# One transformer layer in one kernel: a run of products, a group's key transposes and three first expert products take other places in TensorE's order

## The chip, the cores and the metric

One core of a Trainium2 chip runs the whole program. The metric is the device time of an execution in microseconds (us); the profiler's span runs from the first to the last instruction of one execution.

## The reference

Four sequences of 512 tokens, width 64, pass a token stage, an attention stage and a layer of eight experts. Cut to what matters here:

```python
def attn(x):                                  # x: layer norm of the token stage's h, (4, 512, 64)
    content, values = x @ mc_w + mc_b, x @ ve_w + ve_b
    ao = (gelu(concat(x, pp) @ hop_w1 + hop_b1) @ hop_w2 + hop_b2).reshape(B, L, H, P + 1)
    center = tanh(ao[..., :P]) * pi           # width, weights: from the last column and the deltas
    # queries: sums over 5 window deltas of cos/sin(pos + center + 0.1 * delta), weighted
    key_ph = tanh(x @ cpe_w + cpe_b) * pi
    gate = sigmoid(gelu(x @ sg_w1 + sg_b1) @ sg_w2 + sg_b2)
    ctx = cumsum(x @ kce_w + kce_b) / pos
    st_ph = tanh(gelu(concat(x, ctx) @ ksk_w1 + ksk_b1) @ ksk_w2 + ksk_b2) * pi
    # causal sums: pos phases * content read by the queries, storage phases * gated values read by the keys
    return x + layer_norm(mh_out + kv_ret) @ out_w + out_b

def ffn(x):                                   # x: layer norm of h after attention
    _, idx = top_k(x @ Wg + bg, 2)
    mask = one_hot(idx, 8).sum(-2)
    h = gelu(einsum('td,edh->teh', x, W1) + b1)
    return einsum('ted,te->td', einsum('teh,ehd->ted', h, W2) + b2, mask)
```

## The kernel before

The four sequences are worked in two groups of two (`g` 0 and 1); a group's 1024 tokens lie in eight tiles of 128 rows. Each engine has its own program, and each program is made of the same six stages: T (token), P (project), Q (queries), C (chunks), W (weights) and X (experts), one generator per stage and group. The string `ORDER` names a stage and a group at each place; `follow` advances that generator by one `yield`. So all engines follow one hand-written order, each runs its own part of a step in program order, and semaphores set the rest.

Where a step of one engine's stage holds nothing, it only yields. SP issues its loads at the start and its stores from the end of each output; it does not follow ORDER. POOL's stages C and X are only yields.

What the change touches:

- *Projection of group 1 on TensorE* (`project`, L718 on): transposes of x (L728); the position part of the hop product (L761); `joint(c, i)` for tile rows c = 0 and 1, each a bias product (L735) and a product of 128x320 (L737) that holds content, values and key phases, into banks 3 and 0 in turn; `hop_and_gate` (L742, L745); `last_joints`, which repeats `joint` for c = 2 and 3 and first waits until ScalarE has copied the bank before out of the way (L453, `vk_set`); a yield; `storage` (L750, L752). Next come 27 fillers, then the products on the hop activation (L787) and on the gate (L791). In ORDER, one step of C for group 0 stands at that yield: the transposes of its keys (L843).
- *Fillers* (`spin_products`, L624): products of a constant bf16 tile into a bank that nobody reads, as many as the program says between two waits.
- *Stage X of group 0*: layer norm of h3 on ScalarE and VectorE; transposes of x2 (L954) and gate scores (L963); x split into a high and a low part (`xhl`) and transposed to `xp1` (L975, cast by ScalarE at L583); VectorE's choice of two experts, which writes flags as rows beside the low part (L1479 to L1497); transposes of low part and flags to `xp2` (L995, cast at L588); then for each expert a first product of `w1hi` with `xp1` (L1014) and a second of `w1lo` with `xp2` (L1015) into the same bank, GELU on ScalarE (L608) and the way back (L1030). The banks of the hidden rows go round 0, 1, 3.
- *Stage Q of group 1*, between those steps: on ScalarE eight scalings of the stored key phases (L509), an arctangent (L512), a rounding by adding a large number (L518), sines; on VectorE the argument of the arctangent (L1340), sums (L1362), the rounding's other half (L1368), the query products and sums (L1376 to L1387).
- *Stage C of group 1*: transposes of keys into banks 4 and 5 (L843), copied by ScalarE (L542); transposes of queries (L860), copied (L547); scores into banks 4 and 5 (L871, L876), masked by VectorE (L1401); states and outputs.

Of the kernel before, what the change touches and what calls it, by code (L numbers as in the profile page):

```python
# [45 lines left out]
P = 128  # L46
# [11 lines left out]
C1 = 6.28125  # L58
# [25 lines left out]
         "C0 P1 C0 P1 C0 Q1 C0 Q1 C0 Q1 C0 C0 X0 X0 Q1 X0 C1 Q1 Q1 X0 Q1 X0 X0 X0 X0 Q1 X0 C1 C1 X0 C1 X0 C1 "  # L84
# [21 lines left out]
def tower(nc, ids, dist, mask, early, folded, late, ffn, mrows, out):  # L106
# [4 lines left out]
    with ExitStack() as ctx:  # L111
# [156 lines left out]
        hid_bank = (0, 1, 3)  # L268
        ksk_bank = (2, 6)
# [28 lines left out]
        def pair(t, c):  # L298
            return t[:, c, :, :].rearrange("p f d -> p (f d)")

# [103 lines left out]
        def _(act):  # L404
# [82 lines left out]
            def queries(g):  # L487
# [17 lines left out]
                if g:  # L505
                    act.wait_ge(S["k_feat"], 2 * g + 1)
                    act.wait_ge(S["gcr_set"], 2)
                    for t in range(8):
                        ins = nc.scalar.mul(feat[:, g, 0, t, D:P], feat[:, g, 0, t, D:P], gcr[:, g, t:t + 1])  # L509
                    ins.then_inc(S["stored_q"], 1)  # L510
                act.wait_ge(S["at_arg"], g + 1)
                nc.scalar.activation(wscr[:, 3], wscr[:, 2], ACT.Arctan).then_inc(S["at_set"], 1)  # L512
# [60 lines left out]
            def experts(g):  # L573
# [26 lines left out]
                for n in range(19):  # L600
                    if n == 10:
                        copy_y(0)
                    if n < 16:
                        at = 16 * g + n
                        act.wait_ge(S["hid_mm"], at + 1)
                        if at >= HB:
                            act.wait_ge(S["y_mm"], (at - HB) // 2 + 1)
                        nc.scalar.activation(hid[:, at % HB], bank[hid_bank[at % 3]][:, :], ACT.Gelu).then_inc(S["hid_set"], 1)  # L608
                    if n == 18 and g == 0:
                        copy_y(1)  # L610
                    yield
# [7 lines left out]
        def _(pe):  # L619
# [98 lines left out]
            def project(g):  # L718
                pe.wait_ge(late_in, 16)
                if g:  # L720
                    pe.wait_ge(S["center_set"], 1)
                    spin_products(10, 2)
# [43 lines left out]
                if g:  # L766
                    hop_and_gate()
                    last_joints()
                    yield
                    pe.wait_ge(S["h1_norm"], NG)  # L770
                    storage()
                    pe.wait_ge(S["h_mean_set"], NG)
                    spin_products(4, 7)
                    pe.wait_ge(S["phi_set"], 1)
                    spin_products(5, 7)
                    pe.wait_ge(S["th_sum"], 2)
                    spin_products(5, 7)
                    pe.wait_ge(S["th_set"], 2)
                    spin_products(6, 7)
                    pe.wait_ge(S["cos_set"], 1)  # L780
                    spin_products(3, 7)
                    pe.wait_ge(S["cos_set"], 2)
                    spin_products(4, 7)
# [46 lines left out]
            def chunks(g):  # L830
# [33 lines left out]
                def scores(c):  # L864
                    at = g * NC + c
                    pe.wait_ge(S["qtr_set"], 2 * g + c // 2 + 1)
                    pe.wait_ge(S["ktr_set"], 2 * g + 2)
                    if c:
                        pe.wait_ge(S["s_masked"], 2 * at - 1)
# [73 lines left out]
            def experts(g):  # L943
# [33 lines left out]
                yield  # L977
                if g == 0:
                    spin_products(3, 2)
                    pe.wait_ge(S["at_arg"], 2)  # L980
                    spin_products(6, 2)
                    pe.wait_ge(S["phi_set"], 2)
# [4 lines left out]
                    spin_products(6, 2)  # L987
                    pe.wait_ge(S["first_best"], 1)
# [15 lines left out]
                def hidden(n):  # L1004
# [3 lines left out]
                    if n == E or (n == 1 and g == 0):  # L1008
# [3 lines left out]
                    o = bank[hid_bank[(16 * g + n) % 3]][:, :]  # L1012
                    toks = slice(k * 512, (k + 1) * 512)
                    nc.tensor.matmul(o, w1hi[:, e * HID:(e + 1) * HID], xp1[g][:, toks], start=True, stop=False)  # L1014
# [598 lines left out]
```

## Time and profile before

| | us |
|---|---|
| median of 2 runs | 163.51 (163.37 to 163.65) |
| profiled execution | 163.58 |
| its span | 161.9 |
| TensorE busy | 149.8 (93%) |
| TensorE weight loads busy | 85.0 |
| VectorE busy | 113.6 (70%) |
| ScalarE busy | 83.5 (52%) |

TensorE's busy time counts the fillers: 126 of them, 31.4 us. They are work for nobody, so a high share of TensorE does not say that TensorE is late. In the timelines below, "PE" is TensorE, "PEld" its weight loads, "ACT" ScalarE, "DVE" VectorE. In a timeline an instruction's time includes what overlaps with the next one; in the chain of work that ended last each piece counts only what it adds.

### The profile page before, as it was taken

Reading aid. Unit: us, or ns where it says so; the run is one execution under the profiler, and the core shown is the slowest. Engines: PE = TensorE matmul, PEld = TensorE weight load, DVE = VectorE, ACT = ScalarE, POOL = GpSimd, SP = SyncE. Lnnn points to the kernel's source line nnn. Section 1 sums busy time; section 2 is a strip of 40 time slices with the busy share of each in tenths; the row PEclk is TensorE's granted clock in tenths of the full one; section 3 lists DMA queues with packets and bytes.
Section 4 is the critical chain, followed back from the end, with each engine's and each line's share of the span. In section 5 each row is a group of like instructions: output and inputs, shape, how many; then the busy total and the mean of one; then the engine's idle time right before and its main releaser. Section 6 shows DMA issues by size and latency. Waiting matters only on the chain.

```text
span 161.9 us, 2380 instructions
## 1 busy us (share of the span) xinstructions
PE 149.8 (93%) x816; PEld 85.0 (53%) x816; DVE 113.6 (70%) x339; ACT 83.5 (52%) x149; POOL 8.9 (6%) x38
## 2 busy tenths in 40 slices
PE   5899999979997999989999779999999999899991
PEld 1383375336693425467876337475576454553621
DVE  6999969978689888997598896893352888040202
ACT  3001153378568926973549368975215465744621
POOL 5311400050000000000000000000000000000000
PEclk9999999999999999999999999999999999999998
DMA  4899970400000000000000000000000000002011
GB/s 118 291 431 422 421 300 6 130 0 0 0 0 0 6 0 0 0 2 0 4 0 0 0 4 0 0 0 2 4 0 0 0 4 0 0 13 52 3 32 32
DMA packets 3779, 9.21 MB, mean 57 GB/s; under 512 B 2356, under 2 KB 2484, under 8 KB 3256
## 3 DMA queue, kind: packets, MB, share of 16 engines
q1 hardware_dynamic: 3768, 9.08, 15.4%
q8 instruction: 6, 0.10, 0.2%
q14 instruction: 5, 0.04, 0.1%
HBM read 8.55 MB, written 0.52 MB: 56 GB/s over the span
## 4 chain that ended last, share of the span: by engine, by line
PE 57%; DVE 33%; issue 5%; ACT 3%; POOL 0%; DVEq 0%; POOLq 0%
PE bank L1030 10%; PE bank L1014 6%; PE bank L624 5%; PE bank L1015 5%; PE bank L680 3%; DVE dist_sb L1155 2%; PE bank L658 2%; DVE invpos L1105 2%; PE bank L871 2%; DVE rs_v L1101 2%; PE bank L737 1%; DVE dist_sb L1314 1%; PE bank L637 1%; PE bank L975 1%; PE bank L801 1%
## 5 line engine op out<-in xcount | busy, mean ns | idle before, releaser
L624 PE MATMUL bank<-spin 128*128 128x512 bf16 x126 | 31.4, 393 | 2.9 <-POOL spin L340 2.0
L608 ACT ACTIVATE hid<-bank 128x512 f32<-128x512 f32 x32 | 17.8, 602 | 19.3 <-PE bank L1015 19.3
L624 PEld LDWEIGHTS bank<-spin 128*128 128x128 bf16 x126 | 12.1, 101 | 18.3 <-issue 4.1
L1030 PE MATMUL bank<-hid,ffn_sb 128*64 128x512 f32 x64 | 16.4, 612 | 0.0
L1014 PE MATMUL bank<-xp,w1hi 128*128 128x512 f32 x32 | 14.6, 457 | 0.4 <-ACT xp L588 0.4
L1507 DVE TENSOR_TENSOR h<-bank,h 128x256 f32<-128x256 f32 (+1 forms) x5 | 1.8, 366 | 18.2 <-PE bank L1041 12.3
L1015 PE MATMUL bank<-xp,w1lo 128*128 128x512 f32 x32 | 12.6, 395 | 0.0
L1401 DVE TENSOR_TENSOR dist_sb<-bank,fold_sb 128x256 f32<-128x256 f32 x16 | 6.0, 418 | 7.9 <-PE bank L876 7.3
L1014 PEld LDWEIGHTS bank<-xp,w1hi 128*128 128x128 f32 x32 | 6.0, 188 | 7.5 <-ACT hid L608 3.8
L680 PE MATMUL bank<-dist_sb,neigh 128*64 128x512 f32 x32 | 9.4, 709 | 0.0
L1155 DVE TENSOR_TENSOR dist_sb<-dist_sb,mask_in 128x1024 f32<-128x1024 f32 x8 | 9.2, 1217 | 0.0
L409 ACT COPY neigh<-bank 128x512 f32<-128x512 f32 x2 | 1.2, 585 | 11.6 <-PE bank L658 11.6
L1030 PEld LDWEIGHTS bank<-hid,ffn_sb 128*64 128x64 f32 x64 | 3.4, 135 | 6.3 <-issue 3.6
L680 PEld LDWEIGHTS bank<-dist_sb,neigh 128*64 128x64 f32 x32 | 3.1, 165 | 6.2 <-issue 5.2
L1015 PEld LDWEIGHTS bank<-xp,w1lo 128*128 128x128 f32 x32 | 6.1, 189 | 0.5
L871 PE MATMUL bank<-dist_sb 64*128 64x256 f32 x16 | 5.6, 428 | 0.5 <-ACT dist_sb L547 0.5
L737 PE MATMUL bank<-fold_sb,proj 128*128 128x320 f32 x16 | 5.8, 465 | 0.0
L658 PEld LDWEIGHTS bank<-tables,onehot 100*128 100x128 f32 x32 | 5.4, 261 | 0.8 <-DVE tables L1126 0.8
L1101 DVE TENSOR_REDUCE rs_v<-sq 128x8 f32<-128x520 f32 x6 | 4.1, 690 | 2.3 <-ACT sq L422 1.7
L876 PE MATMUL bank<-dist_sb 64*128 64x128 f32 x32 | 5.7, 297 | 0.0
L658 PE MATMUL bank<-tables,onehot 100*128 100x64 f32 x32 | 5.6, 348 | 0.0
L417 ACT COPY thn<-bank 128x512 f32<-128x512 f32 x2 | 1.2, 585 | 7.7 <-PE bank L680 7.7
(275 smaller groups left out, 307.8 us busy)
## 6 DMA issues: line engine op xcount, KB each, us to landing
dist_sb<-in_dist SPq DMA_DIRECT2D x4, 1024.0 KB, 11.5
mask_in<-in_mask SPq DMA_DIRECT2D x2, 512.0 KB, 8.4
fold_sb<-in_folded SPq DMA_DIRECT2D x1, 998.0 KB, 11.2
ffn_sb<-in_ffn SPq DMA_DIRECT2D x1, 816.0 KB, 17.9
late_sb<-in_late SPq DMA_DIRECT2D x1, 728.5 KB, 16.4
mask_in<-in_mrows SPq DMA_DIRECT2D x1, 512.0 KB, 3.4
out<-h SPq DMA_DIRECT2D x8, 64.0 KB, 1.7
early_sb<-in_early SPq DMA_DIRECT2D x1, 167.0 KB, 2.4
```

Source lines behind the costliest of these rows:

```text
L608: nc.scalar.activation(hid[:, at % HB], bank[hid_bank[at % 3]][:, :], ACT.Gelu).then_inc(S["hid_set"], 1)
L624: nc.tensor.matmul(bank[i][:, :], spin[:, 0:P], spin[:, :], start=True, stop=True)
L658: mm = nc.tensor.matmul(b3(5 if g == 0 else 7)[:, t], onehot[:, at:at + P], tables[:, D:2 * D], start=True, stop=True)
L680: mm = nc.tensor.matmul(rows(f), neigh[:, b, j], dist_sb[:, b, j], start=False, stop=(j == NC - 1), skip_group_check=True)
L737: nc.tensor.matmul(bank[i][:, 0:VK], x_t[:, c * P:(c + 1) * P], K["vk_bd"], start=(g == 0), stop=True).then_inc(S["vk_mm"], 1)
L871: nc.tensor.matmul(bank[4][:, 0:2 * P], k_t[lo, c, 0], q_t[lo, c].rearrange("p f i -> p (f i)"), start=True, stop=True).then_inc(S["s_mm"], 1)
L1014: nc.tensor.matmul(o, w1hi[:, e * HID:(e + 1) * HID], xp1[g][:, toks], start=True, stop=False)
L1015: nc.tensor.matmul(o, w1lo[:, e * HID:(e + 1) * HID], xp2[g][:, toks], start=False, stop=True).then_inc(S["hid_mm"], 1)
L1030: mm = nc.tensor.matmul(bank[2][j * D:(j + 1) * D, :], K["e_w2"][:, (e + j) * D:(e + j + 1) * D], hid[:, (at + j) % HB], start=False, stop ...
L1101: link(nc.vector.tensor_reduce(rs_v[:, 0:8], squares[:, :, :], AX_X, ALU.add))
L1155: nc.vector.tensor_tensor(dist_sb[:, b, rows], dist_sb[:, b, rows], mask_sb[:, b, rows], ALU.mult).then_inc(S["dist_masked"], 1)
L1401: nc.vector.tensor_tensor(s_m[:, c % 2, k], bank[4 + k][:, 0:2 * P].rearrange("p (f l) -> p f l", f=2), tri2, ALU.mult).then_inc(S["s_mask ...
```

## The change

Edits of order and of three banks; nothing is computed otherwise.

1. In the projection of group 1, `last_joints` stands ahead of the yield and `hop_and_gate` behind it. So the four key and value products follow each other, then come group 0's key transposes, then hop and gate. The fillers ahead of x become 14 (10), and those behind the last cosine 7 (4).
2. In ORDER, C1's first step stands behind the first step of X0 and no longer behind its third: group 1's key transposes follow the transposes of x2, with their copies on ScalarE.
3. ScalarE does two of the eight scalings ahead of the arctangent, six behind it.
4. The first products of experts 0, 1 and 2 are issued between the fillers ahead of the flags, into banks 4, 5 and 3; three fillers go. The second products for these experts follow in their old place. The wait for the second half of `xp2` moves from expert 1 to expert 4, and scores of group 1 wait until ScalarE has read banks 4 and 5.

```diff
@@ -81,7 +81,7 @@
 
 
 ORDER = ("T0 T0 T0 T0 T1 T1 T0 T0 T1 T0 T1 P0 P0 T1 P0 T1 Q0 P0 T1 W0 P0 Q0 P1 Q0 P1 Q0 C0 Q0 Q0 P1 Q0 Q0 P1 C0 "
-         "C0 P1 C0 P1 C0 Q1 C0 Q1 C0 Q1 C0 C0 X0 X0 Q1 X0 C1 Q1 Q1 X0 Q1 X0 X0 X0 X0 Q1 X0 C1 C1 X0 C1 X0 C1 "
+         "C0 P1 C0 P1 C0 Q1 C0 Q1 C0 Q1 C0 C0 X0 C1 X0 Q1 X0 Q1 Q1 X0 Q1 X0 X0 X0 X0 Q1 X0 C1 C1 X0 C1 X0 C1 "
          "X0 C1 X0 C1 X0 C1 X0 C1 X0 X1 X0 X0 X1 X0 X0 X1 X0 X0 X1 X0 X0 X1 X1 X1 X1 X1 X0 X1 X1 X1 X1 X1 X1 "
          "X1 X1 X1 X1 X1 X1 X1 X1 X1 X1").split()
 
@@ -266,6 +266,7 @@
             hid_mm hid_set y_base b2_hi b2_lo y_mm y_copied yt_mm y_set""".split()
         S = {n: sem(n) for n in names}
         hid_bank = (0, 1, 3)
+        first_bank = (4, 5, 3)
         ksk_bank = (2, 6)
         x_bank = (0, 4)
         turn_bank = (6, 4)
@@ -297,6 +298,9 @@
 
         def pair(t, c):
             return t[:, c, :, :].rearrange("p f d -> p (f d)")
+
+        def hid_rows(at):
+            return bank[first_bank[at] if at < 3 else hid_bank[at % 3]][:, :]
 
         def flat(t):
             return t.rearrange("p a b -> p (a b)")
@@ -505,11 +509,14 @@
                 if g:
                     act.wait_ge(S["k_feat"], 2 * g + 1)
                     act.wait_ge(S["gcr_set"], 2)
-                    for t in range(8):
+                    for t in range(2):
+                        nc.scalar.mul(feat[:, g, 0, t, D:P], feat[:, g, 0, t, D:P], gcr[:, g, t:t + 1])
+                act.wait_ge(S["at_arg"], g + 1)
+                nc.scalar.activation(wscr[:, 3], wscr[:, 2], ACT.Arctan).then_inc(S["at_set"], 1)
+                if g:
+                    for t in range(2, 8):
                         ins = nc.scalar.mul(feat[:, g, 0, t, D:P], feat[:, g, 0, t, D:P], gcr[:, g, t:t + 1])
                     ins.then_inc(S["stored_q"], 1)
-                act.wait_ge(S["at_arg"], g + 1)
-                nc.scalar.activation(wscr[:, 3], wscr[:, 2], ACT.Arctan).then_inc(S["at_set"], 1)
                 yield
                 for k in range(2):
                     act.wait_ge(S["th_sum"], 2 * g + k + 1)
@@ -605,7 +612,7 @@
                         act.wait_ge(S["hid_mm"], at + 1)
                         if at >= HB:
                             act.wait_ge(S["y_mm"], (at - HB) // 2 + 1)
-                        nc.scalar.activation(hid[:, at % HB], bank[hid_bank[at % 3]][:, :], ACT.Gelu).then_inc(S["hid_set"], 1)
+                        nc.scalar.activation(hid[:, at % HB], hid_rows(at), ACT.Gelu).then_inc(S["hid_set"], 1)
                     if n == 18 and g == 0:
                         copy_y(1)
                     yield
@@ -719,7 +726,7 @@
                 pe.wait_ge(late_in, 16)
                 if g:
                     pe.wait_ge(S["center_set"], 1)
-                    spin_products(10, 2)
+                    spin_products(14, 2)
                 pe.wait_ge(S["x_set"], g + 1)
                 if g:
                     spin_products(2, 2)
@@ -764,9 +771,9 @@
                 joint(0, 3)
                 joint(1, 0)
                 if g:
+                    last_joints()
+                    yield
                     hop_and_gate()
-                    last_joints()
-                    yield
                     pe.wait_ge(S["h1_norm"], NG)
                     storage()
                     pe.wait_ge(S["h_mean_set"], NG)
@@ -780,7 +787,7 @@
                     pe.wait_ge(S["cos_set"], 1)
                     spin_products(3, 7)
                     pe.wait_ge(S["cos_set"], 2)
-                    spin_products(4, 7)
+                    spin_products(7, 7)
                 yield
                 pe.wait_ge(S["hop_set"], g + 1)
                 for c in range(NC):
@@ -865,6 +872,8 @@
                     at = g * NC + c
                     pe.wait_ge(S["qtr_set"], 2 * g + c // 2 + 1)
                     pe.wait_ge(S["ktr_set"], 2 * g + 2)
+                    if g:
+                        pe.wait_ge(S["hid_set"], 2)
                     if c:
                         pe.wait_ge(S["s_masked"], 2 * at - 1)
                     lo, hi = slice(0, D), slice(D, P)
@@ -975,16 +984,25 @@
                         mm = nc.tensor.transpose(bank[i + n][:, t * P:(t + 1) * P], f32[:, 4 * n + t, 0:2 * D], ident)
                     mm.then_inc(S["xp1_mm"], 1)
                 yield
-                if g == 0:
-                    spin_products(3, 2)
+                def first_product(n):
+                    nc.tensor.matmul(hid_rows(n), w1hi[:, n * HID:(n + 1) * HID], xp1[0][:, 0:512], start=True, stop=False)
+
+                if g == 0:
+                    pe.wait_ge(S["w1_hi"], 2)
+                    pe.wait_ge(S["ktr_set"], 4)
                     pe.wait_ge(S["at_arg"], 2)
                     spin_products(6, 2)
+                    pe.wait_ge(S["xp1_set"], 1)
+                    first_product(0)
+                    first_product(1)
                     pe.wait_ge(S["phi_set"], 2)
                     spin_products(5, 2)
                     pe.wait_ge(S["th_sum"], 4)
                     spin_products(6, 2)
                     pe.wait_ge(S["th_set"], 4)
                     spin_products(6, 2)
+                    pe.wait_ge(S["score_read"], 1)
+                    first_product(2)
                     pe.wait_ge(S["first_best"], 1)
                     spin_products(7, 2)
                 yield
@@ -1005,13 +1023,14 @@
                     k, e = n // E, n % E
                     if n == 0:
                         pe.wait_ge(S["xp2_set"], 2 * g + 1)
-                    if n == E or (n == 1 and g == 0):
+                    if n == E or (n == 4 and g == 0):
                         pe.wait_ge(S["xp2_set"], 2 * g + 2)
                     if n >= 3 or g:
                         pe.wait_ge(S["hid_set"], 16 * g + n - 2)
-                    o = bank[hid_bank[(16 * g + n) % 3]][:, :]
+                    o = hid_rows(16 * g + n)
                     toks = slice(k * 512, (k + 1) * 512)
-                    nc.tensor.matmul(o, w1hi[:, e * HID:(e + 1) * HID], xp1[g][:, toks], start=True, stop=False)
+                    if g or n >= 3:
+                        nc.tensor.matmul(o, w1hi[:, e * HID:(e + 1) * HID], xp1[g][:, toks], start=True, stop=False)
                     nc.tensor.matmul(o, w1lo[:, e * HID:(e + 1) * HID], xp2[g][:, toks], start=False,
                                      stop=True).then_inc(S["hid_mm"], 1)
```

## Rows read from the trace of the kernel before

**Rows 1.** The page: shares of the chain that ended last, and granted clock by slice.
```profile
PEclk9999999999999999999999999999999999999998
...
PE 57%; DVE 33%; issue 5%; ACT 3%; POOL 0%; DVEq 0%; POOLq 0%
```

**Rows 2.** Timeline of TensorE, first stretch: start us, us, engine, line, operation, count, idle before.
```profile
51.66 0.61 PE L624 MATMUL bank<-spin 128*128 128x512 bf16 x2 [0.92 <-DVE x L1243]
...
56.49 1.02 PE L742 MATMUL bank<-proj,late_sb 128*128 128x512 f32 x2
...
64.31 5.99 PE L624 MATMUL bank<-spin 128*128 128x512 bf16 x27
70.76 1.06 PE L787 MATMUL bank<-late_sb,proj 128*128 128x8 f32 x8 [0.46 <-ACT proj L458]
```

**Rows 3.** Timeline of TensorE's weight loads, first stretch.
```profile
70.76 0.97 PEld L787 LDWEIGHTS bank<-late_sb,proj 128*128 128x128 f32 x8 [0.95 <-ACT proj L458]
```

**Rows 4.** Timeline of ScalarE, first stretch.
```profile
56.46 0.72 ACT L453 COPY vk<-bank 128x320 f32<-128x320 f32 x2
```

**Rows 5.** Timeline of VectorE, first stretch.
```profile
73.26 0.18 DVE L1272 TENSOR_TENSOR zg<-bank,late_sb 128x32 f32<-128x32 f32 x1
```

**Rows 6.** The chain that ended last, 70 to 98 us: start us, us, what.
```profile
73.84 0.57 ACT dist_sb L547
...
81.10 0.04 DVE dist_sb L1401
```

**Rows 7.** Timeline of ScalarE, second stretch.
```profile
94.54 0.62 ACT L579 CAST xhl<-hc 128x512 fp32r<-128x512 f32 x1 [2.23 <-DVE hc L1466]
95.06 2.01 ACT L509 ACTIVATE feat<-feat,gcr 128x64 f32<-128x64 f32 x8
96.98 0.21 ACT L512 ACTIVATE wscr<-wscr 128x32 f32<-128x32 f32 x1
97.84 1.07 ACT L583 CAST xp<-bank 128x512 fp32r<-128x512 f32 x2 [0.65 <-PE bank L975]
98.80 1.10 ACT L542 COPY dist_sb<-bank 128x512 f32<-128x512 f32 x2
99.75 1.36 ACT L518 ACTIVATE thn<-dist_sb,even 128x512 f32<-128x512 f32 x2
...
108.26 2.06 ACT L608 ACTIVATE hid<-bank 128x512 f32<-128x512 f32 x4 [0.47 <-PE bank L1015]
```

**Rows 8.** Timeline of VectorE, second stretch.
```profile
95.59 0.19 DVE L1340 TENSOR_TENSOR wscr<-csum,wscr 128x32 f32<-128x32 f32 x1
...
97.96 1.30 DVE L1362 TENSOR_TENSOR dist_sb<-dist_sb,phi 128x512 f32<-128x512 f32 x2
100.61 1.30 DVE L1368 SCALAR_TENSOR_TENSOR dist_sb<-thn,dist_sb 128x512 f32<-128x512 f32 x2 [1.35 <-ACT thn L518]
...
105.42 0.20 DVE L1497 TENSOR_SCALAR xhl<-xhl 128x64 fp32r<-128x64 f32 x1
...
109.92 0.49 DVE L1387 TENSOR_TENSOR feat<-q_sc 128x128 f32<-128x128 f32 x2
```

**Rows 9.** The chain that ended last, 96 to 114 us.
```profile
98.24 0.87 PE bank L843 x8
99.11 7.12 PE bank L624 x33
106.23 0.87 PE bank L995 x8
...
107.76 0.23 PE bank L1014
...
109.15 0.26 PE bank L1014
...
110.07 1.01 PE bank L1030 x4
...
113.05 0.43 PE bank L1014
```

More of the change, by code:

```diff
@@ L766, in project @@
                 if g:
-                    hop_and_gate()
                     last_joints()
                     yield
+                    hop_and_gate()
                     pe.wait_ge(S["h1_norm"], NG)
```

## The prediction

> **What bounds the kernel now.** I read the shares of the chain that ended last first, then that chain piece by piece for the two stretches which the change touches, then the timelines of TensorE, ScalarE and VectorE in those stretches. TensorE carries 57% of the chain and VectorE 33%, and the granted clock stands in its top tenth in all slices but the last [rows 1]: there is no clock to win. The kernel fills TensorE's waits with products on a constant tile (L624, "fillers"). They cost nothing while something else is late, and they run in program order, so they cost time as soon as real work behind them is ready. Much of this case hangs on that.
>
> *First stretch, the second group's projection (about 48 to 75 us).* TensorE runs 27 fillers in 5.99 us from 64.31, then waits 0.46 us for the hop activation and starts L787 at 70.76 [rows 2]. VectorE is the busy engine here: it takes L1272 at 73.26 with no wait ahead of it [rows 5]. From the copy of the query transposes at 73.84 the chain runs over TensorE without a break to 81.1, and from there over VectorE [rows 6]. So whatever makes the query transposes late passes into the rest of the kernel.
>
> *Second stretch, ahead of the first experts (about 91 to 111 us).* ScalarE does its work in program order: two casts of xp1 (L583, 97.84), two copies of the second group's key transposes (L542, 98.80), then the rounding L518 at 99.75 [rows 7]. VectorE had finished the first half of that rounding's input at about 98.6 (L1362, two in 1.30 us from 97.96) and stood idle 1.35 us ahead of L1368, which waits for L518 [rows 8]. Behind L1368 come the scores, and the expert flags are written at 105.62 (L1497) [rows 8]. Meanwhile TensorE runs 33 fillers from 99.11 to 106.23, that is 0.216 us each, and the flag transposes L995 follow at once [rows 9]: the flags were there 0.6 us earlier, so here the fillers end last, not the flags. After 111 us the chain is almost all TensorE, so a shift there stays in the end time.
>
> **The second stretch, step by step.** The ORDER line moves one step, C1's first, from behind the xp1 transposes to behind the x2 transposes. It holds eight transposes on TensorE and two copies on ScalarE; on VectorE, POOL and SP it holds nothing, and no transfer.
>
> - *ScalarE.* The copies leave 98.80 and go to about 92.3, where ScalarE was idle for 2.23 us ahead of the cast L579 [rows 7]. They need 1.10 us and are done near 93.4, ahead of that cast's input at 94.5: cost nothing. If that cover were gone they would delay the cast by up to 1.1 us.
> - *Arctangent.* It moves ahead of six of the eight scalings (L509, 2.01 us for eight). Its input is ready at 95.78 (L1340) [rows 8], two scalings end at about 95.6, so it runs near 95.83 instead of 96.98. The six others end at about 97.5, before the xp1 casts at 97.84 [rows 7]: nothing again, with 0.3 us to spare. VectorE reaches the arctangent's reader only behind L1475, so I count no gain either.
> - *L518* can then start at 98.80, right behind the casts; its input is there at 98.61. That is 0.95 us earlier than 99.75, and L1368, the scores and the flags move with it: flags at 104.67, and the last query sum (L1387, ending at 110.41 now) at 109.46 [rows 8].
> - *TensorE.* The eight key transposes, 0.87 us in the chain, leave the slot at 98.24 [rows 9]. They go behind the x2 transposes, where the later waits for the scaled x2 and for xhl leave TensorE idle anyhow. At 98.24 the new block starts: 30 fillers instead of 33, and three first products among them. 30 x 0.216 = 6.47 and 3 x 0.23 (L1014 right behind fillers, 107.76 [rows 9]) = 0.69, so the block ends at 105.40 instead of 106.23: **0.83 us** earlier. Each of its waits (at_arg, phi, th_sum, th_set, score_read, first_best) is met by then; the flags at 104.67 too. The fillers still end last, by 0.7 us.
> - *The expert products.* The first three only need their second halves, at 0.23 each. The fourth still waits for the first GELU (hid_set), which starts behind the first second half: that is one product earlier, 0.23 us. Now the second half of expert 0 ends at 108.22, GELU runs 108.26 to 108.86 [rows 7], and the fourth product ends at 109.41 [rows 9]. Then: fillers behind the transposes end at 106.93, second half at 107.16, GELU to 107.80, weights and product to about 108.34. That is **1.07 us** earlier in all, and L1030, ending at 111.08 now [rows 9], ends at 110.01. The query sum at 109.46 is in time for the transposes behind it, by 0.5 us. Of the 0.69 us of products taken out here, the GELU wait gives back 0.45.
> - The new wait ahead of scores (hid_set 2) is met near 108.3, the scores come at 111.3: nothing.
>
> What no row shows is a filler right behind a first product. From below it costs nothing, as the product behind fillers takes its plain 0.23; from above, a product behind products of another form takes 0.43 (113.05 [rows 9]), 0.20 more. With three products and up to four changes of form that is 0 to 0.8 us. I take 0: the row with fillers is the nearer one.
>
> **The first stretch.** The four key and value products come in one run, the hop and gate products behind the key transposes.
>
> - The third joint product needs the first ScalarE copy out of bank 3. Those copies (L453) run from 56.46, two in 0.72, so the first ends at about 56.89 [rows 4]. TensorE is free for it at 56.49, where L742 stands now [rows 2]; it will start near 56.95. All else in the run is the same instructions in another order, so the fillers start 0.46 us later, at 64.77. Behind the waiting product stand the key transposes, hop, gate and storage.
> - They are 30 instead of 27, as the last four become seven: 64.77 + 6.47 = 71.24. L787 now starts at 70.76 because hop is late [rows 2]. The 0.46 us gap takes most of the three new fillers (0.65), the later start is paid: **0.48 us** lost. It goes into the query transposes and on along the chain of [rows 6]. VectorE's L1272 does not suffer: its input would come at about 73.25.
> - From below this is 0, if the first copy comes sooner or the gap takes more; from above 0.65 + 0.46 = 1.11 if the gap takes nothing. I take 0.48, as each part of it has a row.
> - At L787 the weight load waited with its product: both start at 70.76 [rows 2, 3]. The Trainium skill, "TensorE: Matmul & The Clock Gate", Part 2, step 1, says that TensorE pulls weight loads ahead of running products while products keep their order. By that rule the first of the eight loads (0.97 us in all [rows 3], 0.12 each) would hide behind the last filler; the loss would be 0.36 and the total 0.12 less.
> - 10 fillers become 14 ahead of the second group's x: four cost 0.86 and the gap there is 0.92 [rows 2]; nothing. Without the gap each would cost 0.216.
>
> **Sum.** 0.48 - 1.07 = -0.59 us. The profiled execution took 163.58 us with a span of 161.9, so 162.99 and a span of about 161.3; it lies 0.07 above the median of the runs, 163.51. I say **162.9**.
>
> **Rivals.**
> - *The projection's loss is hidden.* If L787 starts at 70.8 as now, the second stretch stands alone: 163.51 - 1.07 = 162.4. For it: ScalarE's copy at 73.84 stands behind another activation in the chain [rows 6], so a little slack is there. Against: the transposes it reads are ready at about the same moment, and 30 fillers don't fit before 70.76.
> - *The flags don't come earlier,* because L518 is held by something other than the copies. Then the block waits for flags at 105.62 and the transposes start there: 0.6 earlier than 106.23, 0.24 at the products, less 0.48: 163.1 to 163.2. Against: VectorE's idle 1.35 us is put to L518, and L518 follows the copies directly.
> - *Slower: changes between fillers and products cost time.* Place: the block from 98.24. Price 0.20 per change as above, four changes, 0.8; with 0.48 against 1.07 the time is 163.7. It decides from an extra 0.59 us in the block. For it: the 0.43 of L1014 at 113.05. Against: 0.23 right behind fillers at 107.76 [rows 9].
>
> **How the numbers follow.** Forecast 0.50 (162.6 to 163.1); projection hidden 0.20 (162.2 to 162.6); flags not earlier 0.15 (163.0 to 163.4); slower 0.15 (163.5 to 164.1). The range 162.2 to 163.7 leaves out some of the last case and little of the second, under 2 in 10. 2%, 3.3 us, is about what a measurement of this kernel can tell from no change; every case lies well inside it: same 0.96, faster 0.02, slower 0.02 for what I have not seen.
>
> **What would show it.** Right: the first L453 copy releases the third joint product near 56.95, L787 starts near 71.2 with no idle time ahead; in the second stretch, 0.48 later throughout, L518 starts near 99.3, flags near 105.15, L995 near 105.9 straight behind a filler, the query transposes near 110.5. Wrong: L787 still at 70.8; L1368 still idle over a microsecond; fillers behind L1014 spaced wider than 0.22; L995 waiting for flags; or a granted clock below full between 48 and 111 us.

## The result, and the profile after

| | before | after |
|---|---|---|
| median, us | 163.64 (163.29 to 166.23, 10 runs) | 165.78 (164.94 to 166.22, 11 runs) |
| ratio after / before | | 1.0125, 95% interval 1.0095 to 1.0154 |
| profiled execution, us | 163.58 | 164.95 |
| its span, us | 161.9 | 163.2 |
| mean granted clock | 0.997 | 0.954 |

The kernel became slower by 1.25%, where 162.9 us was forecast. Executions of one kernel differ in whether TensorE's granted clock falls from 2.4 to 1.2 GHz on the way, and the mean clock of each, with its time, tells which they are; this ratio leaves out the three slowest of the kernel before (166.0 to 166.2).

The page after, beside [rows 1]: the clock by slice, and the chain's shares.

```profile
PEclk9956999999999857999999999999999999999998
...
PE 59%; DVE 22%; DMA 7%; ACT 5%; issue 4%; SPq 1%; DVEq 0%; ACTq 0%
```

Slices 14 to 16, about 53 to 65 us, no longer stand at nine (slices 3 and 4: last section). The same stretch in steps of one microsecond (busy time of TensorE, its weight loads, VectorE, ScalarE and POOL with counts, then granted clock, DMA share, GB/s):

```profile
55.00:56.00 1.00, 0.74 (x3) 0.29 (x2) 0.93 (x4) 0.92 (x3) 0.00 (x0) 1.00 0.02 8
56.00:57.00 1.00, 1.00 (x3) 0.48 (x2) 0.86 (x6) 0.00 (x0) 0.00 (x0) 0.59 0.00 0
...
62.00:63.00 1.00, 1.00 (x6) 1.00 (x5) 0.97 (x3) 0.57 (x1) 0.00 (x0) 0.50 0.00 0
63.00:64.00 1.00, 1.00 (x5) 0.24 (x3) 0.34 (x1) 0.79 (x3) 0.00 (x0) 1.00 0.00 0
```

From about 56.2 to 63 us the clock is 0.50. The timeline of TensorE there answers to [rows 2] (start us, us, engine, line, operation, count, idle before; L735 after is L728 before, L742 is the bias product L735, L744 the 320-column product L737, L794 is L787):

```profile
50.94 0.65 PE L735 MATMUL bank<-fold_sb,x 128*128 128x128 f32 x4
...
53.85 0.80 PE L742 MATMUL bank<-fold_sb,ones 1*128 1x320 f32 x2
54.58 0.81 PE L744 MATMUL bank<-fold_sb,proj 128*128 128x320 f32 x2
55.65 0.95 PE L742 MATMUL bank<-fold_sb,ones 1*128 1x320 f32 x2 [0.26 <-ACT vk L457]
56.52 1.44 PE L744 MATMUL bank<-fold_sb,proj 128*128 128x320 f32 x2
57.89 1.43 PE L742 MATMUL bank<-fold_sb,ones 1*128 1x320 f32 x2
...
61.33 1.86 PE L850 MATMUL bank<-fold_sb,feat 128*128 128x128 f32 x8
...
66.80 6.64 PE L631 MATMUL bank<-spin 128*128 128x512 bf16 x30
73.28 0.95 PE L794 MATMUL bank<-late_sb,proj 128*128 128x8 f32 x8
```

Each fp32 product stands as two instructions (x2). Up to 55.4 one product starts 0.73 us behind the other, as before. Then comes the wait for ScalarE's copy (0.26 us of idle time). The third joint product starts 4.71 us after the x transposes; L742 of the kernel before, whose place it takes, started 4.29 after them, so the delay is 0.42 us where 0.46 was forecast. From 56.52 on the same products are 1.36 us apart, and the key transposes take 1.86 instead of 1.04. From the x transposes to the fillers it is 15.86 us (50.94 to 66.80); before it was 12.11 (52.20 to 64.31 [rows 2]). L794 starts straight behind the last filler at 73.28, with no idle time.

The second stretch, with the rows that answer to [rows 7], [rows 8] and [rows 9]. ScalarE's timeline:

```profile
94.66 1.07 ACT L549 COPY dist_sb<-bank 128x512 f32<-128x512 f32 x2
...
98.22 0.23 ACT L515 ACTIVATE wscr<-wscr 128x32 f32<-128x32 f32 x1 [0.17 <-DVE wscr L1359]
...
101.20 1.34 ACT L525 ACTIVATE thn<-dist_sb,even 128x512 f32<-128x512 f32 x2
```

VectorE's, with L1272's counterpart (L1291) first:

```profile
75.25 0.19 DVE L1291 TENSOR_TENSOR zg<-bank,late_sb 128x32 f32<-128x32 f32 x1 [1.95 <-PE bank L798]
...
102.03 1.30 DVE L1387 SCALAR_TENSOR_TENSOR dist_sb<-thn,dist_sb 128x512 f32<-128x512 f32 x2 [0.45 <-ACT thn L525]
...
106.85 0.20 DVE L1516 TENSOR_SCALAR xhl<-xhl 128x64 fp32r<-128x64 f32 x1
```

And the chain that ended last (start us, us, what):

```profile
100.64 1.29 PE bank L631 x6
...
102.40 3.68 PE bank L631 x17
106.08 0.23 PE bank L988
...
107.83 0.87 PE bank L1013 x8
...
111.43 1.01 PE bank L1049 x4
```

Everything before this stretch is 2.40 us later than before (the xp1 transposes start at 99.55, before at 97.15). Take 2.40 off: the moved copies start at 92.26 and the arctangent at 95.82 (forecast near 92.3 and 95.83), L518's counterpart (L525) starts at 98.80 and L1368's (L1387) at 99.63, where 98.80 and 99.66 were forecast. The block of fillers and products takes 7.19 us, from 100.64 to 107.83; 7.16 was forecast. L1049 ends at 112.44, 1.04 us nearer to the xp1 transposes than L1030 was.

The balance of the two spans, cut at the x transposes, L787, the xp1 transposes and the end of L1030:

| part | before, us | after, us | difference |
|---|---|---|---|
| start to x transposes | 52.20 | 50.94 | -1.26 |
| to L787 / L794 | 18.56 | 22.34 | +3.78 |
| to the xp1 transposes | 26.39 | 26.27 | -0.12 |
| to the end of L1030 / L1049 | 13.93 | 12.89 | -1.04 |
| to the end | 50.82 | 50.76 | -0.06 |

The first line is not the change's: the instructions there are the same but for the four added fillers, and those cost nothing (the x transposes start 0.60 us after VectorE has finished x in both). In this execution the products of 512 columns in the first 18 us ran faster than in the profiled execution of before (last section).

### The profile page after: what moved, and what is told of

Read it like the earlier page. It is cut to its first block, busy times and chain, and to the rows that moved or that the text cites. A ratio compares the mean times of both kernels' runs of the same rounds, so it can differ in the third digit from the quotient of the medians.

```text
span 163.2 us, 2393 instructions
## 1 busy us (share of the span) xinstructions
PE 152.0 (93%) x820; PEld 86.8 (53%) x820; DVE 113.7 (70%) x339; ACT 83.7 (51%) x149; POOL 8.8 (5%) x38
## 4 chain that ended last, share of the span: by engine, by line
PE 59%; DVE 22%; DMA 7%; ACT 5%; issue 4%; SPq 1%; DVEq 0%; ACTq 0%
PE bank L631 10%; PE bank L1049 10%; DMA fold_sb<-in_folded 7%; PE bank L1033 6%; PE bank L1034 4%; PE bank L744 3%; DVE dist_sb L1174 2%; PE bank L880 2%; DVE rs_v L1120 2%; PE bank L742 1%; PE bank L757 1%; PE bank L752 1%; PE bank L984 1%; PE bank L798 1%; PE bank L808 1%
## 5 line engine op out<-in xcount | busy, mean ns | idle before, releaser
L631 PE MATMUL bank<-spin 128*128 128x512 bf16 x130 | 33.0, 397 | 2.0 <-POOL spin L344 2.0
L1049 PE MATMUL bank<-hid,ffn_sb 128*64 128x512 f32 x64 | 16.4, 612 | 0.0
L1033 PE MATMUL bank<-xp,w1hi 128*128 128x512 f32 x29 | 13.3, 460 | 0.7 <-ACT xp L595 0.4
L1033 PEld LDWEIGHTS bank<-xp,w1hi 128*128 128x128 f32 x29 | 5.4, 187 | 7.7 <-ACT hid L615 4.3
L687 PE MATMUL bank<-dist_sb,neigh 128*64 128x512 f32 x32 | 8.8, 650 | 0.0
L744 PE MATMUL bank<-fold_sb,proj 128*128 128x320 f32 x16 | 7.1, 549 | 0.0
L1049 PEld LDWEIGHTS bank<-hid,ffn_sb 128*64 128x64 f32 x64 | 3.4, 135 | 6.3 <-issue 3.6
L744 PEld LDWEIGHTS bank<-fold_sb,proj 128*128 128x128 f32 x16 | 3.0, 219 | 3.9 <-issue 3.6
L1395 DVE TENSOR_TENSOR q_sc<-q_sc,mag 128x512 f32<-128x512 f32 x8 | 5.0, 686 | 0.0
```

The lines of the kernel that those rows point to most:

```text
L631: nc.tensor.matmul(bank[i][:, :], spin[:, 0:P], spin[:, :], start=True, stop=True)
L687: mm = nc.tensor.matmul(rows(f), neigh[:, b, j], dist_sb[:, b, j], start=False, stop=(j == NC - 1), skip_group_check=True)
L744: nc.tensor.matmul(bank[i][:, 0:VK], x_t[:, c * P:(c + 1) * P], K["vk_bd"], start=(g == 0), stop=True).then_inc(S["vk_mm"], 1)
L1049: mm = nc.tensor.matmul(bank[2][j * D:(j + 1) * D, :], K["e_w2"][:, (e + j) * D:(e + j + 1) * D], hid[:, (at + j) % HB], start=False, stop ...
```

## The experiments

The times of single executions fall into groups, and each goes with a mean clock. At 0.995 to 1.00 no fall is recorded. At about 0.977 with the lower times a fall is recorded only in the first 15 us, and these executions are about 1.1 us *shorter*, as the one above was at 50.94. The others, most at 0.953 to 0.958 or at 0.975 to 0.979 and 2 us longer, have a fall later. Where it lies is seen only in the profiled ones; "fall" and "no fall" below speak of this last group, which for executions that were not profiled is read from time and clock alone. The ratios below mix the groups in other shares for each run, so like is compared with like.

| kernel | no later fall: executions, us (clock over 0.99) | no later fall (early one only) | later fall |
|---|---|---|---|
| before, first chip (30) | 8, 163.4 to 163.7 | 9, 162.3 to 162.5 | 13, 165.2 to 166.2 |
| before, second chip (11) | 7, 163.4 to 163.7 | 1, 163.0 | 3, 165.2 to 166.2 |
| before, third chip (11) | 6, 163.3 to 163.6 | 0 | 5, 165.2 to 165.4 |
| the changed kernel (12) | 0 | 0 | 12, 164.9 to 166.5 |
| proj_only (6) | 0 | 0 | 6, 166.0 to 167.6 |
| second_only (12) | 4, 162.3 to 162.6 | 0 | 8, 164.2 to 165.1 |
| order_only (6) | 2, 162.6 | 1, 161.4 | 3, 164.3 to 165.3 |
| old_order (6) | 4, 162.0 to 162.7 | 2, 161.2 | 0 |
| fill_wait (6) | 4, 163.0 to 163.4 | 2, 161.7 | 0 |
| bias32 (6) | 3, 162.4 to 163.3 | 3, 161.7 to 162.1 | 0 |
| bias128 (12) | 9, 162.0 to 162.9 | 3, 161.2 to 161.3 | 0 |
| joints_fill (12) | 6, 163.5 to 164.3 | 6, 162.6 to 163.3 | 0 |
| after_4 (4) | 0 | 0 | 4, 164.4 to 165.6 |
| before_bias128 (6) | 0 | 0 | 6, 164.7 to 166.8 |
| best (6) | 0 | 1, 161.2 | 5, 162.7 to 165.1 |
| best2 (6) | 3, 161.5 to 162.3 | 3, 160.7 to 160.8 | 0 |

The first chip ran proj_only, second_only, bias128 and joints_fill, the second order_only, after_4, before_bias128 and best, the third old_order, fill_wait, bias32 and best2. The changed kernel itself was not run again beside them; the kernel before has later falls on all three.

Two theories stood at the start: the clock's fall is the whole loss (A), or it is incidental and the wait and the fillers lose the time (B).

**The two parts apart.** proj_only is the kernel before with the projection's edits alone:

```diff
-                    spin_products(10, 2)
+                    spin_products(14, 2)
-                    hop_and_gate()
                     last_joints()
                     yield
+                    hop_and_gate()
                     ...
-                    spin_products(4, 7)
+                    spin_products(7, 7)
```

> The projection part alone on the kernel before: key and value products in one run, hop and gate behind the key transposes, 14 and 7 fillers. Theory A (in this order TensorE's granted clock falls to 1.2 GHz in the run of products, and that is the whole loss): the clock is 0.5 over about 56 to 63 us and L787's counterpart starts over 2 us after the hop activation is ready; about 2.4 us above before, 166. Theory B (the clock is incidental; the loss is the wait for the first copy and three more fillers, as in the prediction): 0.5 above before, 164.1.

Measured 167.08, ratio 1.0240 (1.0189 to 1.0291). All six executions have the fall. The profiled one has a clock of 0.50 from about 57 to 63.8 us, and its L787 starts at 73.27, as in the changed kernel. Theory B fell: against executions of the kernel before without a later fall the loss is 3.1 us or more, not 0.5. Theory A's 166 was low.

second_only is the changed kernel with this part undone (the diff above reversed).

> The changed kernel with the projection of the kernel before (hop and gate ahead of the last two joint products, 10 and 4 fillers): the moved key transposes, the split scalings and the three first products alone. Theory A and B both expect the predicted gain of this part, 1.07 us: 162.5, with a clock near 1 between 52 and 65 us. If this part costs something too, it is at or above 163.6.

Measured 164.29, ratio 1.0033 (0.9986 to 1.0080): a miss for the median, and neither theory had it. But eight of twelve executions have a later fall with the *old* order of products; none of the eight was profiled, so its place is not shown. Like against like, 162.3 to 162.6 stands against 163.4 to 163.7, a gain of 1.1 us, and 164.2 to 164.5 (clock 0.957) against 165.2 to 165.6 (0.953 to 0.955), a gain of 1.0. So the second part does what was forecast, and the kernel before has a later fall too, in 13 of 30.

**How the second part divides.** order_only is the kernel before with ORDER and the split scalings:

```diff
-... C0 C0 X0 X0 Q1 X0 C1 Q1 Q1 X0 ...
+... C0 C0 X0 C1 X0 Q1 X0 Q1 Q1 X0 ...
```

> The kernel before with the moved step of ORDER and the split scalings alone: no first products ahead, all 33 fillers. By the prediction's sum L518's counterpart starts 0.95 us earlier, the flags too, and the block of fillers, which starts where the key transposes stood, ends 0.87 us earlier: 162.7 against 163.6. The first products would then be worth only the remaining 0.2. If the first products are what counts, this is 163.4 or more.

Measured 163.47, ratio 0.9911 (0.9853 to 0.9969). Without a later fall 162.6 (clock 0.999) against 163.35 to 163.7: 0.9 us, as the sum had it (0.87). The first products would add about 0.2 to that (1.1 in second_only less 0.9). Its profiled execution happens to have the fall, in a projection which is that of the kernel before, instruction by instruction (L738 and L740 here are L735 and L737 there):

```profile
53.89 1.28 PE L740 MATMUL bank<-fold_sb,proj 128*128 128x320 f32 x2
55.11 1.43 PE L738 MATMUL bank<-fold_sb,ones 1*128 1x320 f32 x2
...
61.20 0.80 PE L738 MATMUL bank<-fold_sb,ones 1*128 1x320 f32 x2
```

Here the clock falls near 54 us, during the first 320-column product, and comes back near 61. So the order before does not rule the fall out; it is only rarer there.

**What lets the clock fall.** old_order is the changed kernel with hop and gate ahead of the last joints again; 14 and 7 fillers stay.

```diff
+                    hop_and_gate()
                     last_joints()
                     yield
-                    hop_and_gate()
```

> The changed kernel with hop and gate ahead of the last two joint products again, all else as changed (14 and 7 fillers too). Theory A1 (the order of the products decides: in a run of one-row and 320-column products the clock always falls): the clock falls in part of the executions only, as it does in the kernel before; executions without a fall take 162.4 to 162.7. Theory A2 (the order is incidental, the fall comes from what stands ahead of 56 us): it falls in all of them, 165 to 166.

Measured 162.20, ratio 0.9865 (0.9808 to 0.9923), no fall in six. Part of that ratio is the five falls of the kernel before on this chip: like against like it is 162.0 to 162.7 against 163.3 to 163.6. Against the changed kernel, which falls in twelve of twelve, the order of two blocks is the only difference: A1 holds for the changed kernel. It did better than A1 said, since second_only, which has 10 and 4 fillers, still falls in eight of twelve. So the seven more fillers are what is left to have kept the clock here, if the chip is not, and they cost nothing:

```profile
50.88 0.66 PE L735 MATMUL bank<-fold_sb,x 128*128 128x128 f32 x4
...
62.99 6.64 PE L631 MATMUL bank<-spin 128*128 128x512 bf16 x30
69.47 1.02 PE L794 MATMUL bank<-late_sb,proj 128*128 128x8 f32 x8
```

From x transposes to L794 it is 18.59 us; before it was 18.56. Which of the two sets of fillers does it was not tried.

fill_wait puts two fillers into the wait:

```diff
                 joint(1, 0)
                 if g:
+                    spin_products(2, 2)
                     last_joints()
```

> The changed kernel with two fillers in the wait ahead of the third joint product, and nothing else. Theory C (the 0.26 us of idle time lets the clock fall): no fall, 163. Theory A1 (the one-row products do): it still falls, 165 to 166.

Measured 162.98, ratio 0.9898 (0.9834 to 0.9962), no fall in six. Two fillers (0.43 us of work, 0.26 of it in the wait) give back 2.8 us of the median:

```profile
56.80 0.59 PE L631 MATMUL bank<-spin 128*128 128x512 bf16 x2
57.32 0.80 PE L742 MATMUL bank<-fold_sb,ones 1*128 1x320 f32 x2
...
65.25 6.64 PE L631 MATMUL bank<-spin 128*128 128x512 bf16 x30
71.72 0.95 PE L795 MATMUL bank<-late_sb,proj 128*128 128x8 f32 x8
```

That would speak for theory C, the idle time, if the next run did not keep the wait. bias32 takes 32 equal rows of 1/32 for each bias product, instead of one row of ones; sums, columns and the number of instructions stay:

```diff
-nc.tensor.matmul(bank[i][:, 0:VK], ones[0:1, 0:P], K["vk_b"][0:1, :], start=True, stop=False)
+nc.tensor.matmul(bank[i][:, 0:VK], part[0:32, :], K["vk_b"][0:32, :], start=True, stop=False)
```

> The changed kernel with bias products over 32 equal rows of 1/32 instead of one row. If working rows of the array are what tells: something between the changed kernel and the run over 128 rows, so the clock falls in some or all executions, and the products keep the spacing of one-row products only where it falls. If any number of rows above one is enough: no fall, 162 to 163.

Measured 162.23, ratio 0.9885 (0.9828 to 0.9941), no fall in six. The wait of 0.26 us is there, the products keep their 0.73 us throughout, and the clock stays:

```profile
52.51 0.66 PE L737 MATMUL bank<-fold_sb,x 128*128 128x128 f32 x4
...
57.22 0.80 PE L746 MATMUL bank<-fold_sb,part 32*128 32x320 f32 x2 [0.26 <-ACT vk L459]
57.95 0.81 PE L748 MATMUL bank<-fold_sb,proj 128*128 128x320 f32 x2
...
65.15 6.64 PE L633 MATMUL bank<-spin 128*128 128x512 bf16 x30
71.62 0.95 PE L798 MATMUL bank<-late_sb,proj 128*128 128x8 f32 x8
```

So in the new order neither the wait alone (bias32 keeps it) nor the one-row products alone (fill_wait keeps them) let the clock fall; it took both. old_order does not part the order from the wait, since hop and gate stand in the wait's place there. And the wait is not needed everywhere: the projection of second_only has none, and eight of twelve fall. This run also gives the price of the new order without a fall: 52.51 to 71.62 is 19.11 us, 0.55 more than before.

bias128 takes 128 rows.

> The changed kernel with each bias product (one row by 320 columns) made over 128 equal rows of 1/128 instead: as many products and columns, but all 128 rows of the array work. Theory A1 (it is the one-row products in the run that let the clock fall): the clock stays at 1 near 57 us and the time is 163.0. Theory A2 (what lets it fall is the wait and what stands ahead of it, whatever the rows): the clock falls as in the changed kernel, 165 to 166.

Measured 162.26, ratio 0.9958 (0.9925 to 0.9992), no fall in twelve, although the wait grew: these products are 0.54 us apart, so TensorE is sooner at the copy.

```profile
56.51 0.81 PE L746 MATMUL bank<-fold_sb,part 128*128 128x320 f32 x2 [0.66 <-ACT vk L459]
57.16 0.70 PE L748 MATMUL bank<-fold_sb,proj 128*128 128x320 f32 x2
57.69 0.70 PE L746 MATMUL bank<-fold_sb,part 128*128 128x320 f32 x2
```

joints_fill has two fillers at each of three places, ahead of the third joint product and behind each of the last two:

```diff
+                    spin_products(2, 2)
                     last_joints()
...
                         joint(c, i)
+                        spin_products(2, 2)
```

> The changed kernel with two fillers ahead of the third joint product and two behind each of the last two, six in all, 1.3 us of TensorE's time of which the wait for the copy hides 0.3. Theory A, if fillers hold the clock: no fall near 57 us, so TensorE gets through the run about 3 us sooner and pays 1.0 for the fillers; about 2 us below the changed kernel, 163.5. Theory B: 1.0 us above the changed kernel. If fillers don't hold the clock: the same as theory B.

Measured 163.40, ratio 1.0032 (0.9997 to 1.0067), no fall in twelve: theory A's figure. The four fillers more than fill_wait cost 0.87 us from x transposes to L794's counterpart (20.08 against 19.21).

**The later fillers.** after_4 has 4 instead of 7 fillers behind the last cosine.

> The changed kernel with 4 instead of 7 fillers behind the last cosine, so 27 in all. Where the clock falls these fillers start late and all of them stand ahead of work that is ready: 0.65 us below the changed kernel. If they fill a gap, as the prediction's sum has it for 0.46 of their 0.65 us: no more than 0.2 below.

Measured 164.94, ratio 1.0082 (1.0033 to 1.0131). From x transposes (51.74) to L794 (73.48) it is 21.74 us, 0.60 less than with 7: where the clock has fallen, all three stand ahead of work that is ready.

**Fewer rows elsewhere, and a version that beats both.** before_bias128 is the kernel before with 128-row bias products.

> The kernel before with its four bias products over 128 equal rows of 1/128 instead of one row, and nothing else. Theory A (few-row products let the clock fall in the projection, in the kernel before too, in those of its executions that take 165 to 166): no execution has a granted clock that goes with such a fall, all lie at or below 163.6. If the clock falls there for another reason, the executions spread as before, up to 166.

Measured 165.15, ratio 1.0111 (1.0063 to 1.0158): a plain miss. All six have a fall. In the profiled one it is at another place: the clock stands at 1.00 from 48 to about 72.6 us and at 0.50 from there to 76. best (second_only with 128-row bias products and 4 instead of 7 fillers behind the first maximum) shows the same in its profile:

> The moved key transposes, split scalings and first products, the projection in the order of the kernel before, bias products over 128 rows, and 4 instead of 7 fillers behind the first maximum, since the flags are ready 0.7 us ahead of the transposes in the changed kernel. Theory A: no fall of the clock; 1.07 us from the moved steps and 0.65 from the fillers, and what shorter bias products give: about 161.5 where the kernel before takes 163.5. If the fillers don't hold the transposes back: 162.2.

Measured 163.93, ratio 0.9928 (0.9858 to 0.9997). The run of products ends sooner, 27 fillers do not reach to the hop activation, and TensorE idles ahead of the products of 8 and 2 columns. Timeline and steps of best:

```profile
70.87 1.06 PE L798 MATMUL bank<-late_sb,proj 128*128 128x8 f32 x8 [0.96 <-ACT proj L464]
71.86 1.56 PE L802 MATMUL bank<-late_sb,proj 64*128 64x2 f32 x8
...
74.17 1.92 PE L871 MATMUL bank<-fold_sb,feat 128*128 128x128 f32 x8
```

```profile
72.00:73.00 1.00, 1.00 (x7) 1.00 (x7) 0.97 (x2) 0.00 (x0) 0.00 (x0) 0.61 0.00 0
73.00:74.00 1.00, 1.00 (x4) 0.69 (x5) 0.77 (x3) 0.18 (x1) 0.00 (x0) 0.50 0.00 0
```

Here 0.96 us of idle time, the four products of 8 columns and the first of 2 columns stand ahead of the fall at 72.2. With 30 fillers (bias128, old_order) there is no such gap, and no fall. best2 therefore keeps the changed kernel's 14 and 7 fillers, with 128-row bias products, and takes three fillers out ahead of the flag transposes only:

```diff
                     pe.wait_ge(S["first_best"], 1)
-                    spin_products(7, 2)
+                    spin_products(4, 2)
```

> The changed kernel in full with bias products over 128 rows, and 4 instead of 7 fillers behind the first maximum. If those fillers hold back the flag transposes: 0.65 us below the run with bias products over 128 rows alone, so 160.6 to 162.0 with no fall of the clock. If the flags set the time: no difference from that run.

Measured 161.13, ratio 0.9819 (0.9763 to 0.9875), no fall in six: 0.5 us below bias128 in the executions with the early fall only (160.7 to 160.8 against 161.2 to 161.3). The block from the xp1 transposes' end to the flag transposes takes 6.55 us by the chain, 0.64 less than in the changed kernel, so the fillers did hold the transposes back. The flags now end at nearly the same moment as the last filler: VectorE writes them at 103.36 (the first fence below), the weight loads of the flag transposes waited 0.41 us for them (the second), and the last filler ends at 103.49 in the chain.

```profile
103.16 0.20 DVE L1520 TENSOR_SCALAR xhl<-xhl 128x64 fp32r<-128x64 f32 x1
```

```profile
103.41 0.86 PEld L1017 LDWEIGHTS bank<-fold_sb,xhl 128*128 128x128 f32 x8 [0.41 <-DVE xhl L1520]
```

It beats both kernels: 161.5 to 162.3 where no fall is recorded, against 163.3 to 163.6 of the kernel before on the same chip.

## Why the prediction was wrong

- *The step that failed* is in the first stretch: "All else in the run is the same instructions in another order, so the fillers start 0.46 us later". Counted from the x transposes they started 3.75 us later. I priced each instruction at its full-clock duration and read "there is no clock to win" from [rows 1], as if the clock belonged to the kernel and not to the order of its work. The order decided it: twelve of twelve executions fall with the new order, none of six with the old one and the same fillers (on a chip where the kernel before falls in five of eleven).
- That a granted clock below full between 48 and 111 us would prove me wrong stood in the last paragraph, but no rival had it and no price was set on it. The price is 3.2 us: 22.34 us from x transposes to L787's counterpart in the changed kernel, 19.11 in bias32.
- *The term itself was right where the clock holds*: 0.48 was forecast, 0.55 measured (bias32), of which the later third joint product is 0.42 of the forecast 0.46.
- *The copy and its readers.* "VectorE's L1272 does not suffer" was wrong with the fall: its counterpart started at 75.25 instead of 73.26, after 1.95 us of idle time. Without it, in bias32, it starts with no wait ahead, as forecast.
- *Ten to fourteen fillers at nothing, four to seven for part of their length*: by the clock they seem worth more than their time. Old order with 10 and 4 falls in eight of twelve, with 14 and 7 in none of six (another chip).
- *The second stretch held in its steps and its sum*: 1.04 us of 1.07; L518, L1368 and the end of the block came within 0.03 us of the forecast, and the fillers, not the flags, ended last (107.83 against flags at 107.05). order_only gives 0.9 of it without the first products. The slower rival of that stretch fell: 17 fillers behind a product took 3.68 us, 0.216 each, so changes between fillers and products cost nothing.
- The trace agrees with the rule of the Trainium skill, "TensorE: Matmul & The Clock Gate", Part 2, step 1, that the prediction drew on for L787's weight load: with no wait ahead, the loads of L794 start at 73.06, 0.22 us ahead of its products, and L794 and L798 start 0.88 us apart instead of 0.99. In bias32 the query transposes come 0.44 us later than before, counted from the x transposes.
- The slower case had 0.15, by a mechanism that did not occur; the range ended at 163.7. The measured change is within 2%, the case that had 0.96, but by luck: a loss of 3.2 us that no case had priced, added to the forecast's -0.59, stayed below 3.3.

The Trainium skill, "TensorE: Matmul & The Clock Gate", Part 1, says that the throttled state is the default and that activity releases it. These runs fit that: with the new order the clock stayed at 1.00 with two fillers in the wait of 0.26 us, or with 32 rows in place of one. But TensorE was never idle from 51 to 55 us of the profile after, waited only those 0.26 us, and the clock still fell at 56.2.

What stays open: why the kernel before falls in only some executions, and where; whether the added fillers are what keeps the old order from falling, and which set of them.

## What to carry to other kernels

A reorder of TensorE's work is not priced by adding up the same instructions: look at what stands in a row afterwards (waits, products of one row or of few columns), and give the fall of the clock a price and a chance of its own, from a run at 1.2 GHz. When a kernel's executions lie in groups, compare those with the same mean granted clock; here that turned a ratio of 1.0033, which tells nothing, into a gain of 1.0 to 1.1 us. Before fillers are taken out or a stretch is made shorter, see whether they were what kept the clock.

## What the runs showed of the hardware

A one-row or 32-row fp32 product between 128-row ones costs more time than one with all rows: the products follow each other every 0.73 us with 1 or 32 rows and every 0.54 with 128. The weight loads differ too: with 32 rows they stand idle 0.44 us between products, with 128 rows no idle time is listed. Timelines of the weight loads, bias32 first, then bias128:

```profile
57.95 0.30 PEld L748 LDWEIGHTS bank<-fold_sb,proj 128*128 128x128 f32 x2 [0.44 <-issue]
58.69 0.29 PEld L746 LDWEIGHTS bank<-fold_sb,part 32*128 32x128 f32 x2 [0.44 <-issue]
```

```profile
56.89 0.46 PEld L748 LDWEIGHTS bank<-fold_sb,proj 128*128 128x128 f32 x2
57.43 0.46 PEld L746 LDWEIGHTS bank<-fold_sb,part 128*128 128x128 f32 x2
```

The recorded clock can't be trusted at the start of an execution. In both profiles it reads 1.00 over the first 5 us, while seven fillers take 3.15 to 3.17 us there, about 0.45 each where they take 0.216 later. In the kernel before it goes on at 1.00, while four instructions of L671 take 1.98 us at 12.42 and 1.08 at 22.72. And a lower mean clock is not a longer time: the profiled execution after, with a recorded fall between about 8.4 and 15.2 us, reached the x transposes 1.26 us sooner. Its first products of 512 columns took 0.63 us instead of 1.09, and the sixteen instructions from 13.57 on 4.42 instead of 5.29. Timelines of TensorE, before, then after:

```profile
1.98 3.17 PE L624 MATMUL bank<-spin 128*128 128x512 bf16 x7 [1.98 <-POOL spin L340]
5.62 1.09 PE L637 MATMUL bank<-thn 4*100 4x512 bf16 x2 [0.48 <-DVE thn L1109]
```

```profile
1.98 3.15 PE L631 MATMUL bank<-spin 128*128 128x512 bf16 x7 [1.98 <-POOL spin L344]
5.62 0.63 PE L644 MATMUL bank<-thn 4*100 4x512 bf16 x2 [0.50 <-DVE thn L1128]
```
